# Graph layers: every far degree looked up in the sum stages, and layer 0's weights and turned products in other PSUM banks

## The diff under test

The lists of fetched chunks go, with the tensor `degree_factors`, its two stores a round and GpSimd's fetches: all three sum stages look every chunk up. In layer 0 the weights of 32 chunks at a time are held in bank 2, so the turned products use two banks instead of three; the wait for the output projection moves from `weigh` to `renew`, for all chunks; and TensorE does its dst look-up two iterations later.

```diff
-        WHELD = 16
-        WUP = [bank[7 - k][:, 256:512].rearrange("p (c x) -> p c x", x=C * HEADS) for k in range(2)]
-        BTc = den[:, 3200:3200 + TS16 * HEADS].rearrange("p (c k x) -> p c k x", k=2, x=C * HEADS)
+        WHELD = 32
+        WUP = bank[2][:, :].rearrange("p (c x) -> p c x", x=C * HEADS)
+        BTc = den[:, 3200:3200 + TS16 * HEADS].rearrange("p (c x) -> p c x", x=C * HEADS)
...
             def weigh(c, b, j):
-                if c >= 5:
-                    v.wait_ge(signal("n_proj"), c - 4)
-                if c in (0, 1, 2 * WHELD, 2 * WHELD + 1):
-                    lo = c // 2
-                    n = min(WHELD, NCH // 2 - lo)
-                    v.tensor_copy(WUP[c % 2][:, 0:n, :], BTc[:, lo:lo + n, c % 2, :])
+                if c % WHELD == 0:
+                    n = min(WHELD, NCH - c)
+                    v.tensor_copy(WUP[:, 0:n, :], BTc[:, c:c + n, :])
                     v.drain()
...
             def renew(c):
-                if c + 5 >= NCH:
-                    v.wait_ge(signal("n_proj"), c + 1)
+                v.wait_ge(signal("n_proj"), c + 1)
...
-                    s_.activation(ZTs[b][:, q * 512:(q + 1) * 512], bank[n_ % 3][:, :], ACT.Copy).then_inc(signal("m_ev"), 1)
+                    s_.activation(ZTs[b][:, q * 512:(q + 1) * 512], bank[n_ % 2][:, :], ACT.Copy).then_inc(signal("m_ev"), 1)
...
-                    if n_ >= 3:
-                        pe.wait_ge(signal("m_ev"), n_ - 2)
+                    if n_ >= 2:
+                        pe.wait_ge(signal("m_ev"), n_ - 1)
...
-            staged(NCH, [(0, turn_weighed), (1, project), (3, out_proj), (0, seek)])
+            staged(NCH, [(0, turn_weighed), (1, project), (3, out_proj), (2, seek)])
...
             g.wait_ge(signal("pos_split"), 1)
-            g.wait_ge(signal("degrees_out"), 32)
-            cleared = 0
-            for i in range(len(BROUGHT) + 1):
-                if i < len(BROUGHT):
-                    bring_degrees(g, 0, i, top)
-                upto = max(0, BROUGHT[i] - 3) if i < len(BROUGHT) else NC1
-                for c in range(cleared, upto):
-                    g.wait_ge(signal("z_done"), c + 1)
-                    g.memset(far[:, C * c:C * c + C, :], 0.0)
-                cleared = upto
+            for c in range(NC1):
+                g.wait_ge(signal("z_done"), c + 1)
+                g.memset(far[:, C * c:C * c + C, :], 0.0)
             g.drain()
             for l in range(1, LAYERS):
-                if l == 2:
-                    g.wait_ge(signal("degrees_out"), 64)
-                    for i in range(len(BROUGHT)):
-                        bring_degrees(g, 1, i, top)
...
                 if l < 2:
-                    for j in range(2):
-                        spread(LOOKUPS[l][j])
-                    sp.wait_ge(signal("r_val"), l + 1)
-                    for h in range(2):
-                        sp.dma_start(at(degree_d, 256 * h, [[512, COLS // 2], [1, 256]]), DEGR[h * (COLS // 2):(h + 1) * (COLS // 2)]).then_inc(signal("degrees_out"), 16)
-                    staged(NC1, [(0, lambda c: spread(c) if c > LOOKUPS[l][1] else None), (5, store)])
+                    staged(NC1, [(0, spread), (5, store)])
...
             def select(c):
                 b = c % 2
-                if c in LOOKUPS[l]:
...
-                else:
-                    i = BROUGHT.index(c)
-                    v.wait_ge(signal(f"n_out{i % 4}"), brought_need(l, i))
+                v.wait_ge(signal("o_mm"), l * NC1 + c + 1)
+                for k in range(C):
+                    u = C * c + k
+                    v.scalar_tensor_tensor(PICK[k], steps[:, :], far_c[:, u:u + 1], bank[2 + 2 * b + k // 2][:, (k % 2) * 256:(k % 2) * 256 + 256],
+                                           ALU.is_equal, ALU.mult, accum_out=DCc[:, u:u + 1])
+                v.drain()
```

More of the change, by code:

```diff
@@ L67 @@
 FETCHED = 24
-BROUGHT = [c for c in range(1, T1 // C) if c % 5 in (0, 3)]
 def dense_of_step(c):
@@ L119, in build @@
         cross_d = dram("one_run_across", (1, 1))
-        degree_d = dram("degree_factors", (SL1, 1))
         big = sb("big", [P, T, ROWF])
@@ L826, in weigh @@
                 v.tensor_tensor(Zs[b], big1[:, tiles(c), :].unsqueeze(2).broadcast_to([P, C, HEADS, F]),
-                                bc(WUP[c % 2][:, c // 2 % WHELD, :].rearrange("p (t h) -> p t h", h=HEADS), F), ALU.mult).then_inc(signal("m_z"), 1)
+                                bc(WUP[:, c % WHELD, :].rearrange("p (t h) -> p t h", h=HEADS), F), ALU.mult).then_inc(signal("m_z"), 1)
             def scan(c):
@@ L953, in turn_weighed @@
                     n_ = 2 * c + q
-                    if n_ >= 3:
-                        pe.wait_ge(signal("m_ev"), n_ - 2)
+                    if n_ >= 2:
+                        pe.wait_ge(signal("m_ev"), n_ - 1)
                     for k in range(C):
-                        ins = pe.transpose(bank[n_ % 3][:, k * P:(k + 1) * P], Zs[b][:, k, 2 * q:2 * q + 2, :].rearrange("p h f -> p (h f)"), ident[:, :])
+                        ins = pe.transpose(bank[n_ % 2][:, k * P:(k + 1) * P], Zs[b][:, k, 2 * q:2 * q + 2, :].rearrange("p h f -> p (h f)"), ident[:, :])
                     ins.then_inc(signal("m_tp"), 1)
@@ L1013, in half_need @@
             return 16 * (l * len(range(b, NC1, 2)) + i // 2 + 1)
[L1015 to L1032, removed]
         def L1_pool(g, top):
@@ L1114, in spread @@
                 def spread(c, l=l):
[L1115 to L1120, removed]
+                    b = c % 2
+                    if l or c >= 2:
+                        sp.wait_ge(signal("o_hot"), l * NC1 + c - 1)
                     sp.dma_start(RB[b], row_d[:, C * P * c:C * P * (c + 1)].broadcast_to([P, C * P])).then_inc(signal(f"o_ids{b}"), 16)
@@ L1271, in place @@
             v.tensor_tensor(pos_i[:, :], DCc, VAL1[:, :], ALU.add)
-            v.drain()
-            v.memset(DCc, 10.0)
             v.memset(TAB[:, 0, :], 10.0)
@@ L1322, in rowsum_dve @@
             if l:
-                v.wait_ge(signal("o_mm"), LOOKUPS_BEFORE[l])
+                v.wait_ge(signal("o_mm"), NC1 * l)
             v.tensor_copy(TAB[0:RB1, 0, :], DEGR)
@@ L1429, in hot @@
                 def hot(c, l=l):
[L1430 to L1436, removed]
+                    b = c % 2
+                    s_.wait_ge(signal(f"o_ids{b}"), half_need(b, l, c))
+                    if c >= 2:
+                        s_.wait_ge(signal("o_mm"), l * NC1 + c - 1)
                     s_.activation(OFF[b], RB[b], ACT.Square, bias=row_of[:, 0:1])
@@ L1524, in bring @@
                 def bring(c, l=l):
[L1525 to L1528, removed]
+                    b = c % 2
                     if c == 0:
                         pe.wait_ge(signal("r_carry"), 2 * l + 2)
-                    pe.wait_ge(signal("o_hot"), LOOKUPS_BEFORE[l] + j + 1)
-                    if j >= 2:
-                        pe.wait_ge(signal("o_val"), l * NC1 + LOOKUPS[l][j - 2] + 1)
+                    pe.wait_ge(signal("o_hot"), l * NC1 + c + 1)
+                    if c >= 2:
+                        pe.wait_ge(signal("o_val"), l * NC1 + c - 1)
                     for k in range(C):
```

## The program it belongs to

```python
edge_index = stack([src, dst])
h = maximum(_layernorm(x), 0.0)
x = x + _L0_gnn_ref(h, edge_index, ...)   # softmax over a receiver's edges, twice
h = maximum(_layernorm(x), 0.0)
x = x + _L1_gnn_ref(h, ..., row=src, col=dst)

# _L0_gnn_ref, per logits
alpha = e / s[receiver]
out += segment_sum(alpha[:, :, None] * delta, receiver)    # then mean over heads, @ w_out

# _L1_gnn_ref
for l in range(3):
    ...                                                    # mask of every edge
    rowsum = segment_sum(mask, row) + 1e-06
    d_inv_sqrt = clip(rowsum ** (-0.5), 0.0, 10.0)
    vals = mask * d_inv_sqrt[row] * d_inv_sqrt[col]
    x = segment_sum(vals[:, None] * x[col], row)
    out = out + x
```

## Where the time went without the edit

| | |
|---|---|
| Median time of three runs | 3068.01 us (3067.27 to 3074.73) |
| The profiled execution, its time and its span | 3066.8 us, 3065.0 us |
| PE busy | 1562.0 us (51%) |
| PEld busy | 1141.0 us (37%) |
| DVE busy | 2225.7 us (73%) |
| ACT busy | 1035.2 us (34%) |
| POOL busy | 1893.2 us (62%) |
| Mean granted clock of TensorE | 0.704 of full speed |

### Its profile

One profiled execution on the slowest core, in us unless ns is written; L12 is line 12 of the kernel. 1 busy time (PEld: TensorE's weight loads), 2 busy tenths in 40 slices (PEclk: granted clock), 3 DMA queues, 4 the chain that ended last, 5 costly groups with the idle time before them and its releaser, 6 DMA issues.

```text
span 3065.0 us, 30516 instructions
## 1 busy us (share of the span) xinstructions
PE 1562.0 (51%) x7612; PEld 1141.0 (37%) x7612; DVE 2225.7 (73%) x5854; ACT 1035.2 (34%) x2116; POOL 1893.2 (62%) x1896
## 2 busy tenths in 40 slices
PE   1123333334310888726666545655666656665663
PEld 0022333233200445414455433534444434444442
DVE  6748999999967878935555634668866769766775
ACT  0014444444420333413333233434443434443221
POOL 0057766665278455667777774647775537773776
PEclk9985555565555877957777766668887668886555
DMA  0023433343320111142222211333332333333443
GB/s 7 0 55 88 118 109 101 112 112 99 95 66 7 30 34 37 41 86 65 61 64 60 53 39 32 68 74 102 105 106 55 68 81 103 109 94 91 125 120 82
DMA packets 279784, 226.51 MB, mean 74 GB/s; under 512 B 161732, under 2 KB 209856, under 8 KB 279482
## 3 DMA queue, kind: packets, MB, share of 16 engines
q1 hardware_dynamic: 221113, 184.48, 21.5%
q0 software_dynamic: 58496, 40.08, 6.2%
HBM read 151.81 MB, written 84.50 MB: 77 GB/s over the span
## 4 chain that ended last, share of the span: by engine, by line
POOL 33%; DVE 25%; issue 14%; DVEq 11%; PE 10%; DMA 3%; ACT 2%; SPq 1%; ACTq 0%; POOLq 0%
POOL big L1063 13%; POOL G L1043 12%; POOL out L1070 6%; PE bank L1536 3%; DVE den L1346 2%; DVE den L408 2%; DVE den L406 2%; PE bank L966 2%; DVEq L833 2%; DVEq L385 2%; DVEq L560 2%; DVE big L1673 2%; POOL regs L1939 1%; DVE den L386 1%; DVE XC L561 1%
## 5 line engine op out<-in xcount | busy, mean ns | idle before, releaser
L1063 POOL DMA_INDIRECT big<-layer_rows,late x392 | 399.1, 1018 | 187.7 <-issue 126.4
L1939 POOL DMA_INDIRECT regs<-in_x,G x200 | 202.9, 1015 | 308.1 <-DVEq L1792 174.2
L1536 PE MATMUL bank<-regs,SQ 99*128 99x256 bf16 x1308 | 262.1, 380 | 86.4 <-ACT SQ L1439 81.8
L1948 POOL DMA_INDIRECT regs<-in_x,G x200 | 210.0, 1050 | 121.7 <-DVE G L530 63.2
L674 POOL DMA_INDIRECT x_after_layer<-big,scat_i x200 | 196.5, 982 | 132.6 <-DVE big L850 84.2
L1070 POOL DMA_INDIRECT out<-G,scat_i x196 | 194.7, 994 | 106.4 <-issue 62.1
L1043 POOL DMA_INDIRECT G<-x_after_layer,own_i x196 | 201.0, 1026 | 70.0 <-issue 60.8
L1346 DVE SCALAR_TENSOR_TENSOR den<-steps,late,bank 128x256 f32<-128x256 f32 x436 | 183.3, 477 | 81.3 <-PE bank L1536 81.1
L1043 POOL DMA_INDIRECT G<-x_after_layer,far_i x196 | 196.8, 1004 | 65.3 <-issue 65.3
L1536 PEld LDWEIGHTS bank<-regs,SQ 99*128 99x128 bf16 x1308 | 168.9, 134 | 165.2 <-ACT SQ L1439 104.1
L1031 POOL DMA_INDIRECT late<-degree_factors,late x152 | 152.1, 1000 | 98.4 <-DMA degree_factors<-den 55.2
(11 more groups left out here) (409 smaller groups left out, 5287.6 us busy)
## 6 DMA issues: line engine op xcount, KB each, us to landing
den<-in_x SPq DMA_DIRECT2D x96, 256.0 KB, 4.0
x_after_layer<-den SPq DMA_DIRECT2D x96, 256.0 KB, 2.3
regs<-x_after_layer SPq DMA_DIRECT2D x96, 256.0 KB, 2.8
out<-regs SPq DMA_DIRECT2D x96, 256.0 KB, 2.1
XC<-row_of_far_degree SPq DMA_DIRECT2D x109, 128.0 KB, 3.4
layer_rows<-TS SPq DMA_DIRECT2D x98, 128.0 KB, 1.9
regs<-sought SPq DMA_DIRECT2D x49, 196.0 KB
regs<-row_of_edge SPq DMA_DIRECT2D x75, 128.0 KB
```

What stands on the lines that cost most here:

```text
L1063: ahead(g, l, REVERSED, lambda u, l=l: g.indirect_dma_start(far[:, tile_of(u // C, u % C), :], None, xt_d[l - 1], bass.IndirectOffsetOnAxi ...
L1536: ins = pe.matmul(bank[2 + 2 * b + k // 2][:, (k % 2) * 256:(k % 2) * 256 + 256], OH[b][0:RB1 + 1, k * P:(k + 1) * P], TAB[0:RB1 + 1, part ...
L1939: g.indirect_dma_start(GR[:, c % DEEP, k, 0, :], None, a["x"], bass.IndirectOffsetOnAxis(ap=own0[:, c * C + k:c * C + k + 1], axis=0), bou ...
L1948: g.indirect_dma_start(GR[:, c % DEEP, k, 1, :], None, a["x"], bass.IndirectOffsetOnAxis(ap=far0[:, c * C + k:c * C + k + 1], axis=0), bou ...
```

## A guess before measuring

VectorE and TensorE holding each other up bound layer 0's loop, and TensorE's low clock paced the sum stages' look-ups: 3068 - 28 (layer 0) + 12 (two sum stages) = 3052 us, range 3030 to 3072.

## On the chip

The kernel now needs 1.4% less time.

| | before | after |
|---|---|---|
| Median, us | 3067.64 (4 runs, 3063.55 to 3074.73) | 3025.40 (4 runs, 3020.49 to 3030.17) |
| Ratio to before | 1 | 0.986, 95% interval 0.9833 to 0.9887 |
| The profiled execution's span, us | 3065.0 | 3019.7 |
| VectorE busy | 73% | 76% |
| Mean granted clock of TensorE | 0.704 | 0.736 |

A forecast was written before the change was run, and what follows sets the result against it.

The forecast's parts named there:

- The waits of layer 0's loop go: Layer 0's weighted-sum loop: VectorE's 2.57 us wait and TensorE's 2.32 us wait in each pair of iterations both go.
- 28 us for that loop: Layer 0's weighted-sum loop (988 to about 1316 us): 28 us off, all on the path.
- the stretch up to 1211 us: First 33 iterations of layer 0's loop: 5.9 us an iteration instead of 6.8, giving 30 us.
- the last 17 iterations: End of layer 0's loop, behind 1211 us: already at about 6.1 us an iteration, so little comes there.
- the pair at 11.8 us: Layer 0's loop: an even-odd pair of iterations falls from 13.65 to 11.8 us, TensorE at a mean clock of 0.76.
- The scatters don't limit: Layer 0's loop: the scatters, four of 1.3 us, don't set the pace.
- 12 us more for looking all chunks up: First two sum stages: 19 fetched chunks of 49 become look-ups, 161 us a stage instead of 155, 6 us more each.
- the floor, 155 us: First two sum stages, all looked up: about 155 us if TensorE's clock rises, as VectorE needs 3.1 us a chunk.
- Fetched chunks saved little: First two sum stages before the change: 155 us, 3.16 a chunk, against look-ups 3.41 us apart, so fetching saved little.
- The way to slower, row loads behind stores: First two sum stages: row loads come late, 3.7 us a chunk, 52 us more in all, 3092 us; slower had chance 0.16.

The follow-up runs named there:

- the sum stages' part alone: All chunks looked up in the sum stages, layer 0 as before, against the kernel before: 3064.51 us, ratio 0.9986.
- layer 0's part: Layer 0's edits (weights in bank 2, wait in renew, dst look-up two iterations later), sum stages as before, against the kernel before: 3040.45 us, ratio 0.9918.

## Looking back

### Why the prediction was wrong

The main cause of the measured outcome has two parts. In layer 0's last loop VectorE and TensorE waited for each other (36.5 us in 17 waits and 56.0 us in 24). The change cuts that loop of waits, VectorE is busy 92% of the time instead of 77%, and the first sum stage begins 38.9 us earlier. In the first two sum stages the added look-ups fill TensorE's long pauses, and its granted clock rises from 0.70 to 0.97 and from 0.71 to 0.93. Twelve matmuls then take 1.48 us instead of 2.77, and VectorE, busy 92% and 90% of the time, sets the pace: the two stages are 8.3 us shorter together, where 12 us more had been forecast.

- **The waits of layer 0's loop go: right.** The forecast named VectorE's 2.57 us wait for the output projection and TensorE's 2.32 us wait before the dst look-up, and both are gone. But it took them as two things to remove. Moving VectorE's wait and the banks alone gave 3036.2 us, moving the look-up alone 3036.9 us, and both together 3040.5 us. The loop ended at the same time in all three: its last `renew`, the addition of a chunk's projected rows, started at 1274.4 to 1274.6 us, and at 1315.1 before. They are two waits in one loop, and cutting either frees it.
- **28 us for that loop: too small; it measured 39 us (last `renew` at 1315.1 and 1275.9).** The forecast had 30 us for the stretch up to 1211 us, next to nothing for the last 17 iterations, and took 28 in all. Up to the 30th `renew`, at 1209.8 us before, the change gave 34.8 us. The term that was mis-sized there is the pair at 11.8 us, which was 11.1 us without the wait, plus 0.7 for a TensorE left at the clock of 0.76 that it had while it waited. It took 11.00 us in the timeline and 11.4 in the mean up to the 30th `renew`, at a clock of 0.90; besides, the first `renew` came 4.6 us earlier. The last twenty, the part taken as already free, gave 4.4 us more (100.9 us instead of 105.3).
- **The scatters don't limit: right, by little.** With the weights read from SBUF and three banks for the turned products, scatters took 1181 ns in the mean instead of 983, and the kernel took 3040.6 us instead of 3025.4.
- **12 us more for looking all chunks up: wrong in sign.** Two terms failed. A look-up was priced half way between its cadence at the low clock (3.41 us, twelve matmuls in 2.77 us) and VectorE's work (3.1 us). But the low clock went with TensorE's long pauses. With look-ups in every chunk the matmuls took 1.48 us, the clock was 0.97, and look-ups followed each other 3.00 us apart, VectorE's work. And the floor, 155 us "if it rises", was too high: it was no less than the stage took before, while 49 chunks took VectorE 139 and 142 us from the first scan to the last, where they had taken 145. The fetches had no part in it: leaving them out, with the pauses kept, left the stages at 175 and 176 us. The clock was low for want of matmuls at the fetched chunks. This is shown by filling the pauses with matmuls that nobody reads, with the chunks still fetched: the clock rose from 0.69 to 0.91, and the stages became 9 and 14 us shorter.
- **"Fetched chunks saved little": right, but for a reason not seen.** A fetched chunk saves VectorE about 1.7 us of 3.0 and could not use it, because of three other holds: look-up matmuls queued behind VectorE's scan, their low clock, and row loads issued behind stores. With the turn back and the copy behind it one iteration later, the stores off the queue of the row loads and TensorE's pauses filled, the same 19 fetched chunks gave stages of 136 us, 34 to 36 us shorter than with all looked up, and a kernel of 2954.4 us.
- **The way to slower, row loads behind stores: a true loop, but not closed here.** With all looked up, moving the stores to another queue changed nothing (3026.8 us). With the chunks fetched and TensorE's pauses filled, moving them alone made the stages 18 and 12 us shorter. With the chunks fetched and the turn back one iteration later a stage took 71 us more (3176.7 us in all). Moving the stores, and ScalarE's copy one iteration later with them, turned that into 2974.6 us, so that how much of the 71 us was the row loads and how much ScalarE's wait for the turn back isn't shown.

What stays open: the sum stages' part alone had a ratio of 0.9986 (0.9955 to 1.0016); its gain shows in the profiles and, on top of layer 0's part, in the times (0.9860 against 0.9918). Why the clock rose in layer 0's loop wasn't tested: TensorE's waits for VectorE there are nearly as long in total as before (42.9 us against 48.9 up to 1275 us). In the sum stages it wasn't tested whether the clock follows the length of the pauses or the amount of work, since filling changes both. Nor was it measured why filled pauses and moved stores together give 26 us a stage, when alone they give 9 and 14, and 4.6 and 2.4.

### What to carry to other kernels

When two engines wait for each other in a loop, look for the loop and cut the cheaper wait; don't add up both. Before pricing more TensorE work by the duration in the trace, ask whether that duration is one at the low clock that goes with pauses which the new work fills; the bound is then the next engine's work per step. Put loads that a pipeline waits for on another queue than stores that wait for the pipeline's end. That pays only where the next engine isn't already full: 12 to 18 us a stage with 19 chunks fetched and the pauses filled, nothing with all looked up.

### What was not expected of the hardware

- Adding 19 times twelve unread matmuls to a stage made it 9 to 14 us shorter, the granted clock going from 0.69 to 0.91 and the twelve useful matmuls from 2.77 us to as little as 1.48.
- One operand's place decided 15 us: with both inputs of VectorE's product in SBUF, the 43 GpSimd scatters that got longer all overlapped it and took 1.90 us in the mean; with one of its inputs in PSUM every scatter took about 0.98 us, overlapped or not.
